# Mixture of experts behind a conditioned norm: token load in two parts, affine columns regrouped, two engines' early work reordered

### What does this kernel compute?

```python
# x [2, 512, 128]; E = 8 experts, FF = 512, top 2; B = 2, T = 512, D = 128
h = layernorm(x) * ln_g + ln_b
h_norm = (h - h.mean(1)) * rsqrt(h.var(1) + 1e-8)              # over the 512 tokens
hyp = relu(subj_emb[subject_ids] @ hyp_w1 + hyp_b1) @ hyp_w2 + hyp_b2
sty = relu(hyp @ sty_w1 + sty_b1) @ sty_w2 + sty_b2
gamma, beta = split(sty, 2)
gamma = softplus(gamma) + 1e-8
h = h_norm * gamma[:, None, :] + beta[:, None, :]
probs = softmax(h @ router_w); gates, idx = top_k(probs, 2); combine = gates / gates.sum()
hid = relu(einsum('nd,edf->nef', h, exp_w1) + exp_b1)
y = einsum('ned,ne->nd', einsum('nef,efd->ned', hid, exp_w2) + exp_b2, combine)
out = rotate(x + y, theta, phi)                                 # pairs of features
```

### What was edited?

- The first batch element's tokens come in two loads of two tiles each, and VectorE waits for the second ahead of tile 2.
- The two parameter loads are cut elsewhere. The first, of 199 columns and all 128 rows, is issued by SyncE behind the tokens instead of by ScalarE's queue, and now holds every bias and the layer norm's columns; the second holds 496 columns.
- GpSimd computes the squares of ln_g and copies ln_g into a column beside the mean; it also makes the rounded part of all of expert 0's weights, half of which ScalarE made before. Expert 1 is split only when the second batch element's token factors are there. Expert 3 is split after routing's result instead of ahead of it.
- ScalarE takes the exponential of the token seed ahead of the copy of the embedding, no longer makes beta, and makes one more half of h (before, VectorE made it).
- VectorE makes beta. The scale and bias are regrouped: all that does not need softplus's logarithm is computed ahead of it, and behind it stand two operations, SCALE and BIAS. For the second batch element this stands behind unit 2 instead of unit 3.
- All four statistics of the second batch element's tokens follow the first element's h; two of them stood ahead of the scale and bias.
- TensorE's filler products on zeros are placed anew: 1.5 instead of 2 behind hyp_w1's product, none behind hyp_w2's and none behind the transposes, 10 instead of 8 behind the style product.

```diff
+DEVIATION_AT = 2
...
-        ("sty_b1", SH // 2, 1), ("sty_b2", P, 2), ("router_w", P, E), ("exp_b1", P, E * FC), ("exp_b2", P, E),
-        ("hyp_w2", SH, SH), ("sty_w1", SH, SH // 2), ("sty_w2", SH // 2, 2 * P)):
+        ("sty_b1", SH // 2, 1), ("sty_b2", P, 2), ("hyp_w2", SH, SH), ("sty_w1", SH, SH // 2),
+        ("sty_w2", SH // 2, 2 * P), ("router_w", P, E), ("exp_b1", P, E * FC), ("exp_b2", P, E)):
...
-PACK_FIRST = PACK["hyp_b1"][1]
+PACK_FIRST = PACK["hyp_w2"][1]
...
-        gamma = sb("gamma", [P, B])
+        gamma_part = sb("gamma_part", [P, B])
...
-        t_s = sb("t_s", [P, B, 12])
-        SCALE, BIAS, MEAN, WIDTH, OFFSET = range(7, 12)
-        FACTOR = RSTD
+        t_s = sb("t_s", [P, B, 13])
+        SCALE, BIAS, GAIN, MEAN, GAIN_R, MEAN_R, REST = range(6, 13)
...
+        x0_rest_loaded = sem("x0_rest_loaded")
...
+        gamma_part_ready = sem("gamma_part_ready")
+        beta_ready = sem("beta_ready")
...
-        w_hi_by_act = sem("w_hi_by_act")
...
-            def load_x(b):
-                sp.dma_start(x_tok[:, b * TT:(b + 1) * TT, :], x_tokens[:, b]).then_inc(x_loaded[b], 16)
+            def load_x(tiles, loaded):
+                b, t = divmod(tiles.start, TT)
+                sp.dma_start(x_tok[:, tiles, :], x_tokens[:, b, t:t + tiles.stop - tiles.start]).then_inc(loaded, 16)
...
-            load_x(0)
+            load_x(slice(0, 2), x_loaded[0])
+            load_x(slice(2, TT), x0_rest_loaded)
+            sp.dma_start(packed[:, 0:PACK_FIRST], params[:, 0:PACK_FIRST]).then_inc(params_loaded, 16)
...
-            load_x(1)
+            load_x(slice(TT, B * TT), x_loaded[1])
...
+            pool.wait_ge(params_loaded, 16)
+            nc.gpsimd.tensor_scalar(g_squared[:, 0:1], ln_g, ln_g, None, ALU.mult).then_inc(g_ready, 1)
+            for b in range(B):
+                nc.gpsimd.tensor_copy(t_s[:, b, GAIN:GAIN + 1], ln_g).then_inc(g_ready, 1)
+            pool.wait_ge(g_ready, 1)
+            nc.gpsimd.tensor_scalar(g_squared[:, 1:2], g_squared[:, 0:1], -0.5, None, ALU.mult).then_inc(g_ready, 1)
...
-                if (e, half) == (0, 0):
-                    pool.wait_ge(w_hi_by_act, 1)
-                else:
-                    pool.wait_ge(w_hi_by_pool, 2 * e + half)
+                pool.wait_ge(w_hi_by_pool, 2 * e + half + 1)
...
-            pool.wait_ge(w_loaded[0], 16)
-            copy_high(0, 1)
-            split_low(0, 0)
-            split_low(0, 1)
-            pool.wait_ge(w_loaded[1], 16)
-            copy_high(1, 0)
-            split_low(1, 0)
-            pool.wait_ge(xn_by_dve, B * TT)
-            copy_high(1, 1)
-            split_low(1, 1)
+            split_expert(0)
+            pool.wait_ge(tok_rstd, B)
+            split_expert(1)
...
+            pool.wait_ge(combine_ready, 1)
             split_expert(3)
-            pool.wait_ge(combine_ready, 1)
             split_expert(4)
...
-            act.dma_start(packed[0:SE, 0:PACK_FIRST], params[0:SE, 0:PACK_FIRST]).then_inc(params_loaded, 16)
...
-            def split_high(half):
-                cols = slice(half * FF, (half + 1) * FF)
-                nc.scalar.activation(w_hi[0][:, cols], w_raw[:, 0, cols], ACT.Copy).then_inc(w_hi_by_act, 1)
...
+            seed_exp(0)
...
-            seed_exp(0)
-            act.wait_ge(params2_loaded, 16)
+            act.wait_ge(params_loaded, 16)
...
-            act.wait_ge(w_loaded[0], 16)
-            split_high(0)
...
-            graw, braw = small_ps[:, 8:8 + B], beta_ps[:, 0:B]
-            gamma_b, beta_b = param("sty_b2")[:, 0:1], param("sty_b2")[:, 1:2]
+            graw, gamma_b = small_ps[:, 8:8 + B], param("sty_b2")[:, 0:1]
...
-            act.wait_ge(subject_mm, 6)
-            nc.scalar.activation(beta[:, :], braw, ACT.Identity, bias=beta_b).then_inc(soft_step, 1)
...
+            affine_half(h_all[:, 0, 1], 1, h_ready)
...
+                    if (b, t) == (0, 2):
+                        dve.wait_ge(x0_rest_loaded, 16)
...
+            def beta_columns():
+                dve.wait_ge(subject_mm, 6)
+                nc.vector.tensor_scalar(beta[:, :], beta_ps[:, 0:B], param("sty_b2")[:, 1:2], None, ALU.add)\
+                    .then_inc(beta_ready, 1)
+            def deviation(b):
+                s = t_s[:, b]
+                dve.wait_ge(g_ready, B + 2)
+                dve.wait_ge(t_seed, 2 * (b + 1))
+                settle(nc.vector.tensor_scalar(s[:, SQUARE:SQUARE + 1], s[:, SEED:SEED + 1], s[:, SEED:SEED + 1],
+                                               s[:, HALF_VAR:HALF_VAR + 1], ALU.mult, ALU.mult))
+                n = step(nc.vector.tensor_scalar(s[:, RSTD:RSTD + 1], s[:, SQUARE:SQUARE + 1], 1.5,
+                                                 s[:, SEED:SEED + 1], ALU.add, ALU.mult))
+                if b == 0:
+                    dve.wait_ge(soft_step, 3)
+                    nc.vector.tensor_scalar(gamma_part[:, :], soft[:, 3 * B:4 * B], GAMMA_EPS, None, ALU.add)\
+                        .then_inc(gamma_part_ready, 1)
+                dve.wait_ge(dve_step, n)
+                settle(nc.vector.tensor_scalar(s[:, GAIN_R:MEAN_R + 1], s[:, GAIN:MEAN + 1], s[:, RSTD:RSTD + 1], None,
+                                               ALU.mult))
...
-                def col(n):
-                    return s[:, n:n + 1]
+                log = soft[:, 2 * B + b:2 * B + b + 1]
+                known = gamma_part[:, b:b + 1]
+                dve.wait_ge(beta_ready, 1)
+                dve.wait_ge(gamma_part_ready, 1)
+                n = step(nc.vector.tensor_scalar(s[:, REST:REST + 1], known, s[:, MEAN_R:MEAN_R + 1], beta[:, b:b + 1],
+                                                 ALU.mult, ALU.add))
...
-                n = step(nc.vector.tensor_scalar(gamma[:, b:b + 1], soft[:, 2 * B + b:2 * B + b + 1], GAMMA_EPS,
-                                                 soft[:, 3 * B + b:3 * B + b + 1], ALU.add, ALU.add))
-                g = gamma[:, b:b + 1]
-                dve.wait_ge(t_seed, 2 * (b + 1))
-                n = step(nc.vector.tensor_scalar(col(SQUARE), col(SEED), col(SEED), None, ALU.mult))
-                dve.wait_ge(dve_step, n - 1)
-                step(nc.vector.tensor_scalar(col(WIDTH), g, ln_g, col(SEED), ALU.mult, ALU.mult))
+                nc.vector.tensor_scalar(s[:, SCALE:SCALE + 1], known, log, s[:, GAIN_R:GAIN_R + 1], ALU.add, ALU.mult)\
+                    .then_inc(affine_ready, 1)
...
-                n = step(nc.vector.tensor_scalar(col(FACTOR), col(SQUARE), col(HALF_VAR), 1.5, ALU.mult, ALU.add))
-                step(nc.vector.tensor_scalar(col(OFFSET), g, col(MEAN), col(SEED), ALU.mult, ALU.mult))
-                dve.wait_ge(dve_step, n)
-                nc.vector.tensor_scalar(col(SCALE), col(WIDTH), col(FACTOR), None, ALU.mult).then_inc(affine_ready, 1)
-                dve.wait_ge(dve_step, n + 1)
-                dve.wait_ge(soft_step, 5)
-                nc.vector.tensor_scalar(col(BIAS), col(OFFSET), col(FACTOR), beta[:, b:b + 1], ALU.mult, ALU.add)\
-                    .then_inc(affine_ready, 1)
+                nc.vector.tensor_scalar(s[:, BIAS:BIAS + 1], log, s[:, MEAN_R:MEAN_R + 1], s[:, REST:REST + 1],
+                                        ALU.mult, ALU.add).then_inc(affine_ready, 1)
...
-            dve.wait_ge(params2_loaded, 16)
-            settle(nc.vector.tensor_tensor(g_squared[:, 0:1], ln_g, ln_g, ALU.mult))
-            nc.vector.tensor_scalar(g_squared[:, 1:2], g_squared[:, 0:1], -0.5, None, ALU.mult).then_inc(g_ready, 1)
...
-            dve.wait_ge(g_ready, 1)
+            dve.wait_ge(g_ready, B + 2)
...
-            token_stats(1, range(2))
+            beta_columns()
+            deviation(0)
...
-            dve.wait_ge(h_hi_ready, H_READY[0])
-            affine_of(h_all[:, 0, 1], xn_t[0][:, 1, :], 0, h_ready)
-            n = token_stats(1, range(2, TT))
-            token_variances(1, n - 2)
+            n = token_stats(1, range(TT))
+            token_variances(1, n)
...
+                elif u == DEVIATION_AT:
+                    deviation(1)
+                    affine(1)
...
-                    affine(1)
...
-            keep_warm(2, T)
+            keep_warm(1, T)
+            keep_warm(1, HALF)
...
-            keep_warm(1, T)
...
-            keep_warm(1, HALF)
...
-            keep_warm(8, T)
+            keep_warm(10, T)
...
-                elif u in (1, 2):
-                    pe.wait_ge(soft_step, 5)
+                elif u == 1:
+                    pe.wait_ge(beta_ready, 1)
+                elif u == 2:
+                    pe.wait_ge(soft_step, 4)
```

### Where does the old version spend its time?

One profiled execution on the slowest core, in us unless ns is written; L12 is line 12 of the kernel. 1 busy time (PEld: TensorE's weight loads), 2 busy tenths in 40 slices (PEclk: granted clock), 3 DMA queues, 4 the chain that ended last, 5 costly groups with the idle time before them and its releaser, 6 DMA issues.

```text
span 108.1 us, 1581 instructions
## 1 busy us (share of the span) xinstructions
PE 101.2 (94%) x448; PEld 78.7 (73%) x448; DVE 81.8 (76%) x183; ACT 81.9 (76%) x147; POOL 72.1 (67%) x107
## 2 busy tenths in 40 slices
PE   5998689979999999999999999999999999999980
PEld 2363578858886888888888888888888888888640
DVE  1489989898998679886836986868686777499950
ACT  3236659996998996969699969696969699996641
POOL 4648919919707649997895894378999899704500
PEclk9999999999999999999999999999999999999999
DMA  3997996000000397992000000000000000002002
GB/s 77 327 356 199 419 417 261 2 0 6 0 3 12 102 259 278 393 422 108 0 0 0 0 0 3 0 0 0 6 0 0 0 0 0 0 3 97 0 0 97
DMA packets 4024, 10.40 MB, mean 96 GB/s; under 512 B 560, under 2 KB 1072, under 8 KB 4016
## 3 DMA queue, kind: packets, MB, share of 16 engines
q1 hardware_dynamic: 3824, 10.25, 25.7%
q0 software_dynamic: 64, 0.00, 0.6%
q10 hardware_dynamic: 128, 0.05, 0.2%
HBM read 9.75 MB, written 0.56 MB: 95 GB/s over the span
## 4 chain that ended last, share of the span: by engine, by line
PE 73%; DVE 15%; ACT 6%; issue 3%; ACTq 0%; DVEq 0%
PE o_all L912 37%; PE z_ps L912 36%; DVE hid_lo L829 3%; ACT z_ps L587 2%; ACT hid_hi L585 2%; DVE rest L798 1%; DVE xn_tok L678 1%; DVE stats L654 1%; DVE red L779 1%; DVE mask L782 1%; DVE h_lo L740 1%; DVE t_stats L686 1%; ACT h_hi L531 1%; DVE h_all L746 1%; ACT out_sb L635 0%
## 5 line engine op out<-in xcount | busy, mean ns | idle before, releaser
L829 DVE TENSOR_TENSOR hid_lo<-z_ps,hid_hi 128x512 fp32r<-128x512 f32 x60 | 40.5, 687 | 14.6 <-ACT z_ps L587 13.8
L585 ACT ACTIVATE hid_hi<-z_ps,packed 128x512 fp32r<-128x512 f32 x51 | 35.3, 693 | 11.6 <-PE z_ps L912 8.3
L587 ACT ACTIVATE z_ps<-z_ps,packed 128x512 f32<-128x512 f32 x60 | 39.5, 659 | 1.0
L912 PE MATMUL z_ps<-h_hi,w_hi 128*128 128x512 f32 x64 | 25.2, 394 | 1.4 <-ACT h_hi L531 1.4
L452 POOL TENSOR_TENSOR y_sum<-y_sum,weighted 128x512 f32<-128x512 f32 x14 | 18.1, 1294 | 11.7 <-DVE weighted L842 11.3
L912 PE MATMUL o_all<-hid_lo,w_hi 128*128 128x512 f32 x64 | 25.3, 395 | 0.6 <-DVE hid_lo L829 0.6
L912 PE MATMUL o_all<-hid_hi,w_hi 128*128 128x512 f32 x64 | 25.1, 392 | 0.0
L912 PE MATMUL z_ps<-h_hi,w_lo 128*128 128x512 f32 x64 | 24.9, 390 | 0.0
L912 PE MATMUL o_all<-hid_hi,w_lo 128*128 128x512 f32 x64 | 24.9, 390 | 0.0
L912 PE MATMUL z_ps<-h_lo,w_hi 128*128 128x512 f32 x64 | 24.6, 392 | 0.3 <-DVE h_lo L740 0.3
L363 POOL TENSOR_TENSOR w_lo<-w_raw,w_hi 128x512 fp32r<-128x512 f32 x16 | 20.6, 1290 | 1.2
(11 more groups left out here) (145 smaller groups left out, 83.7 us busy)
## 6 DMA issues: line engine op xcount, KB each, us to landing
w_raw<-exp_w_dram SPq DMA_DIRECT2D x8, 512.0 KB, 10.0
combine_all<-combine_dram SPq DMA_DIRECT2D x5, 512.0 KB, 9.7
combine_all<-combine_dram SPq DMA_DIRECT2D x6, 256.0 KB, 4.9
x_tok<-x_tokens_dram SPq DMA_DIRECT2D x2, 256.0 KB, 3.4
y_sum<-x_features_dram SPq DMA_DIRECT2D x1, 512.0 KB, 9.7
out_dram<-out_sb SPq DMA_DIRECT2D x1, 256.0 KB, 2.0
packed<-params_dram SPq DMA_DIRECT2D x1, 251.5 KB, 3.1
out_dram<-out_sb SPq DMA_DIRECT2D x1, 192.0 KB, 2.0
```

Of the source, the lines that this page charges most:

```text
L585: nc.scalar.activation(hid_hi[u % NH][:, :], z_ps[u % NZ][:, :], ACT.Relu, bias=bias)\
L587: nc.scalar.activation(z_ps[u % NZ][:, :], z_ps[u % NZ][:, :], ACT.Relu, bias=bias)\
L829: nc.vector.tensor_tensor(hid_lo[u % NH][:, :], hid, hid_hi[u % NH][:, :].bitcast(F32), ALU.subtract).then_inc(lo_ready, 1)
L912: return nc.tensor.matmul(o, l, r, start=start, stop=stop)
```

### How fast was the old version?

| what | value |
|---|---|
| time, three runs | 110.01, 110.17, 113.02 us (median 110.17) |
| the profiled execution's own time | 109.9 us |
| its span | 108.1 us |
| TensorE busy | 101.2 us (94% of the span), 448 matmuls |
| VectorE, ScalarE, GpSimd busy | 81.8, 81.9, 72.1 us |
| granted TensorE clock, mean | 0.998 |
| TensorE waits in the whole span | 1.4 us for h_hi, 1.2 us for zeros, 0.6 us for hid_lo, 0.3 us for h_lo, 0.3 us for combine |

### What did the forecast say?

TensorE was taken as the bound from its first expert product at 11.74 us; 0.65 + 0.2 + 0.05 = 0.9 us off 110.17 us gave 109.3 us, with chance 0.96 of within 2% and 0.02 each of over 2% faster or slower.

### Faster or slower?

New time over old: 1.026, so slower.

The changed kernel takes 113.15 us (median of 6, 112.06 to 114.07), against 111.47 us (109.9 to 113.19) for the kernel before in the same comparison. The ratio is 1.026, 95% interval 1.0168 to 1.0352: it got slower, though the interval doesn't settle whether by more than 2%. The ratios here leave disturbed executions out on both sides, so they are not quotients of these medians.

The account below looks back on a forecast made before the run.

Parts of the forecast that it names:

- mostly an earlier start of unit 0, plus those waits: TensorE past its first expert product at 11.74 us: hardly waits, so gains come from starting earlier and waits of 0.6 and 0.3 us.
- Scale and bias at 10.3 to 10.4 us, 0.65 us earlier: Ahead of unit 0: earlier logarithm and normalisation, two steps behind the logarithm; done at 10.3 to 10.4 instead of 11.0 us.
- the forecast was 0.5 us: Token branch ahead of unit 0: split load and earlier exponential start the normalisation some 0.5 us earlier.
- Expert 0's remainder near 10.4 us, "just inside": GpSimd ahead of unit 0: makes both rounded halves, yet has the first remainder near 10.4 us, just in time.
- the strongest way to a slower kernel: Expert 0's weights arrive 0.85 us later behind five SyncE loads; unit 0 starts unchanged, GpSimd's delay reaches TensorE: 110.9 us.
- The two waits that the forecast counted on: TensorE's waits past its first expert product, 0.6 and 0.3 us; of the 0.6 us wait 0.2 us was counted as gained.
- Expert 3's split behind routing, forecast to cost nothing: GpSimd around routing: the split fills 3.94 us of waiting; GpSimd runs 1 to 1.5 us later, its next consumers have more room.

### Why was the prediction wrong?

**The main cause.** The change made the kernel 2.6% slower (interval 1.7 to 3.5%) because GpSimd now begins to split expert 1's weights (into a rounded part and a remainder) as soon as the factors for normalising the second batch element's tokens are ready. In the kernel before, the second half of that split waited until those tokens were normalised. So GpSimd's work now runs beside VectorE's four normalising operations, which take 3.98 us together instead of 1.12 us. TensorE has its first second products in order behind the transposes of those tokens and starts them 6.06 us after unit 0, its first expert product, instead of 4.62 us. With all of expert 1's split held back until the normalisation again and nothing else changed, the changed kernel took 109.42 us, 0.996 of the kernel before; with the early start of the split put into the kernel before, and nothing else of the change, that took 112.89 us, 1.025 of it.

**The step that failed** was the account of what the change can move at all: the prediction read that TensorE hardly waits past its first expert product, and concluded that what the change can bring is "mostly an earlier start of unit 0, plus those waits". It has no term for the moved wait of expert 1's split, which by itself made the kernel before 2.5% slower. That TensorE didn't wait there in the kernel before was a property of that wait: the second products started 0.4 us behind the start of the four transposes. The profile before had the warning. GpSimd sat idle for 2.30 us ahead of its cast at 15.73 us, released by the normalisation, and at 12.88 us a VectorE operation on 4 columns had taken 0.58 us beside GpSimd's subtraction, where its twin at 4.71 us took 0.17 us:

```profile
4.71 0.17 DVE L663 TENSOR_SCALAR tok_s<-mean_var 128x4 f32<-128x4 f32 x1
...
12.13 1.30 POOL L363 TENSOR_TENSOR w_lo<-w_raw,w_hi 128x512 fp32r<-128x512 f32 x1
...
12.88 0.58 DVE L663 TENSOR_SCALAR tok_s<-mean_var 128x4 f32<-128x4 f32 x1
...
15.73 0.61 POOL L368 CAST w_hi<-w_raw 128x512 fp32r<-128x512 f32 x1 [2.30 <-DVE xn_tok L678]
```

**The clock's share.** After the stretch in which it mostly waited, TensorE's granted clock fell to half from about 20 to 23.5 us. With the early split kept and zeros multiplied during the wait the clock stayed up and the kernel took 112.16 us, 1.023 of before. The stretch behind the stall, up to the second element's logits, was 0.95 us shorter. So the stall is the larger part, and the clock adds up to about 1 us; by the times alone its share isn't separated from nothing. The Trainium skill, "TensorE: Matmul & The Clock Gate", section "What's actually happening", says that the throttled state is the default and that activity releases it. By that rule the trace agrees, with 0.88 us of work in the 2 us before the fall.

**Scale and bias at 10.3 to 10.4 us, 0.65 us earlier:** wrong. With the later split and the old fillers put back, and a high clock throughout, the last of these operations ended at 11.02 us, against 11.00 us before. The normalisation began 0.75 us earlier (5.48 us instead of 6.23 us; the forecast was 0.5 us), but the statistics over the tokens ended at 8.65 us, against 8.59 us: their second half needs transposes that TensorE has in order behind the style chain, which wasn't faster. From the end of those statistics to the bias both kernels take 2.4 us, since the regrouped columns only changed which small operations stand there. The two steps behind the logarithm no longer wait for it; they wait for the other branch.

That is the undisturbed case. In the changed kernel the same stretch took 2.90 us, with the later split alone 3.45 us, with the old fillers alone 3.59 us, and with zeros multiplied in the wait 3.71 us. Two of the regrouped operations work on two columns (0.16 and 0.23 us alone), and beside GpSimd's split of expert 0 they took up to 1.12 and 1.30 us, where the one-column operations of both kernels stayed at 0.20 to 0.28 us. It is the same meeting of VectorE and GpSimd as in the main cause, at a second place, and the forecast has no term for it here either. The traces show it; no run takes it away by itself, so its share in the times stays open.

**Expert 0's remainder near 10.4 us, "just inside":** wrong. It was there at 10.65 to 12.23 us. GpSimd's first cast of expert 0 began at 8.69 to 10.27 us in five profiled executions of the changed load order, against 8.05 and 8.33 us with the old one. With both the later split and the old fillers put back the first remainder came last, at 12.23 us, and unit 0 started 1.26 us behind the bias, instead of 0.74 us as in the kernel before. In the other profiled executions the first remainder was there 1.4 us and more ahead of unit 0, also where the waits name it (2.6 us with the old fillers alone). The prediction named this late load as the strongest way to a slower kernel, at 110.9 us. The late load is real, but it doesn't make the loss: with the later split put back the whole remaining change is at 0.996 (0.990 to 1.002). With the later split and those weights loaded ahead of the second element's tokens, the first cast began at 8.07 us and the time stayed at 109.53 us.

**The two waits that the forecast counted on, 0.6 us for a hidden remainder and 0.3 us for the low half of h:** right in direction. Both are gone; with the later split the stretch from unit 0 to the second element's logits takes 12.37 us instead of 13.12 us. This is what the later start of unit 0, 12.59 us instead of 11.74 us, eats up.

**Expert 3's split behind routing, forecast to cost nothing:** right, as far as the waits show. GpSimd did this split later, and in the profiled execution of the changed kernel TensorE never waited for GpSimd.

**The lower clock of the first 13 us** in the changed kernel's profiled execution can come without the change: the kernel before with the early split alone, whose fillers are the old ones, started unit 0 at 13.42 us in its profiled execution, with fillers 0.42 us apart. With the fillers of before put into the changed kernel it took 112.61 us, 1.026 of before. Of the 1.76 us by which unit 0 starts later in the changed kernel's profiled execution (13.50 us against 11.74 us), 0.98 us had arisen by the end of the statistics, 0.49 us arose between there and the bias, and 0.29 us behind it, where the ten fillers, at the lower clock, end last. Behind unit 0 the two profiled executions differ by 1.8 us (105.81 less 13.50 us, against 102.27 less 11.74 us). How often either kernel meets the low clock at the start wasn't tried, so part of the measured 2.6% (some 2.9 us) may come from it; the fastest executions, 112.06 us against 109.90 us, lie 2.0% apart.

**The fillers and the granted clock.** With the later split and the changed fillers the granted clock of the profiled execution fell early, to 0.60 from 8 to 10 us and 0.55 from 10 to 12 us, and its mean over the span was 0.969 to 0.982 in four of six executions. With the old fillers as well it was 0.995 to 1.0 in five of six. The times don't tell the two apart (109.42 and 109.77 us): unit 0 waited for h in the first of them all the same.

### What carries over to other kernels?

An engine's idle time ahead of a wait can be what keeps another engine fast: before a wait on a side engine is loosened, look up what the neighbour runs in the time that this opens, and whether the bounding engine has work in order behind it. "TensorE hardly waits" is a statement about the present order; read the slack in front of each hand-over, not only the wait. A chain shortened behind one input gains nothing when the other input then comes last, and small operations that are moved beside another engine's work have to be priced there, not alone.

### What did the runs show of the hardware?

A VectorE tensor_scalar of 128x128 f32 from SBUF to SBUF took 0.34 us alone, and 0.63 to 1.44 us beside GpSimd's casts and subtractions of 128x512, in all four kernels with the early split; GpSimd's own 0.61 us and 1.26 to 1.28 us stayed the same there. The Trainium skill, "SBUF — State Buffer", section "Who interferes with whom", says that the two engines share a port pair which one of them holds for a whole instruction while the other blocks fully. By that rule the trace agrees: the four operations took 0.72, 1.44, 0.63 and 1.42 us, near the two sizes of GpSimd's instructions, and were not stretched by one factor. Small operations are not exempt either: a tensor_scalar on 128x2 took 1.30 us instead of 0.23 us beside one GpSimd subtraction, in the kernel with the later split alone, while those on 128x1 kept 0.20 to 0.28 us. VectorE's product of two 128x4 tiles took 1.25 us instead of 0.16 us beside a GpSimd subtraction, in the kernel with the later split and the old fillers put back; that subtraction, begun 0.09 us behind VectorE's own subtraction for the remainder of h, took 1.75 us instead of 1.26 us.

TensorE's level in the first 13 us differed between executions with the same front part: fillers of 512 columns stood 0.24 us apart in one and 0.42 us in another, while the granted-clock column read 1.00 in both.
